# A gated cross-attention and ternary feed-forward layer: who clips w1, and where attention's low half is made

## The chip, the cores and the metric

The kernel runs on one core of a Trainium2 chip. Its engines work side by side, each through its own list of instructions in order, and wait for one another at semaphores: TensorE (PE) multiplies matrices, VectorE (DVE) and ScalarE (ACT) work element by element, GpSimd (POOL) does the same more slowly, and SyncE (SP) issues the transfers. The metric is the device time of one execution in microseconds (us).

## The reference, cut to what matters

Eight sequences of 100 tokens (width 1,024) attend to a context (width 256, causal, 16 heads of 64), then pass through a feed-forward layer (1,024 to 4,096 and back) whose weights are quantised to three values and whose activations to 8 bits.

```python
def weight_quant(w):
    scale = 1.0 / jnp.clip(jnp.mean(jnp.abs(w)), EPS, None)
    return jnp.clip(jnp.round(w * scale), -1.0, 1.0) / scale
def bitlinear(x, w):                    # activation_quant(x): 127 levels per token
    return jnp.einsum('bsd,hd->bsh', xq, wq)
...
x = x + jnp.tanh(g_xattn[0]) * xattn(layernorm(x), ctx_512, Wq, Wkv_expand, Wout)
x = x + jnp.tanh(g_ffn[0]) * ffn(layernorm(x), w1, w2)     # ffn: bitlinear, gelu, bitlinear
```

So w1 (4,096 x 1,024) must be read twice: once for the mean of its magnitudes, once to scale, round and cut it to -1, 0 or 1.

## The kernel before

The attention half runs in slots, one for each of 32 groups (a group is one head for four of the eight sequences). Every engine has its own loop over the slots `s`, so a slot is no fixed time: engines are in different slots at one moment, and semaphores hold them together. Four slots make one pair of heads for all sequences. In even slots TensorE forms two groups' scores (`scores`, lines 1292 to 1316), then projections of a later pair (`project`, K, Q or V by the table `slot_units`, line 202), then it turns one group's probabilities (`turn_p`, line 1318) and weighs V with two groups (`weigh_v`, lines 1327 to 1339). The result of the last lies in PSUM bank 7 as f32 and is stored as two f16 parts: ScalarE makes the high part (line 734), VectorE the low part as the difference (`attn_low`, line 1010), and the next `weigh_v` waits for it (line 1333), since it writes the same bank.

VectorE's slot (lines 1025 to 1059) holds, in order: in even slots the row minima of two groups' scores (`least`, line 1030, which ScalarE's exponentials wait for), the reciprocals of one group's sums (line 1022, which GpSimd's normalisation of line 593 waits for), its share of the tiles rounded in the slot before (`clip_tile`, line 959), in odd slots from 5 the low part, the copies of V out of PSUM (line 955), a scale for the split of a Wq or Wout tile (`scale`), the largest magnitude of the next such tile with a small diagonal mask (`largest`, lines 856 and 858; TensorE's scores wait for the mask), and the low part of a split weight tile (`split_lo`, line 890). ScalarE's slot (lines 705 to 740): four exponentials, its share of the rounded tiles (`sign_tile`, line 663), copies of K and Q, the copy of the turned probabilities (line 728, which `turn_p` and `weigh_v` wait for), the high part, the high part of a split weight (line 644).

w1's second pass lies in slots 15 to 28. GpSimd scales and rounds each 128 x 1,024 tile to int16 (`round_tile`, line 557), two or three tiles a slot after the slot's normalisation; a tile waits for its data and for the clip or sign of the tile four before it, whose int16 buffer it takes (line 556). In the next slot the tile is cut to three values in fp8: by VectorE with min and max (line 962) or by ScalarE with a sign (line 666). `by_dve` (line 342) says which. SP's loads into the four staging buffers wait for the roundings, in one queue with the loads of Wq, Wkv and Wout. w2 is measured in slots 28 to 43 and rounded during the first feed-forward product. After the attention slots come the output projection (`out_proj`, begun in slots 29 to 31 by `HEAD_START`), the second layer norm beside it, the first product with w1 (line 1421), the second with w2 (line 1458).

Of the kernel before, what the change touches and what calls it, by code (L numbers as in the profile page):

```python
# [48 lines left out]
NTILE = FC  # L49
# [15 lines left out]
def flamingo_layer(nc, x_tok, x_t, ctx_t, wq, wkv, wv, wout, w1, w2, g_attn, g_ffn, out_t):  # L65
    with ExitStack() as ctx:
# [138 lines left out]
        for c in range(1, KC):  # L205
            s = 4 * (c - 1)
# [13 lines left out]
        for c in range(1, KC):  # L220
            s = 4 * (c - 1)
# [46 lines left out]
        def score_bank(g):  # L268

            return bank[(3, 4, 6)[g % 3]]  # L270
# [5 lines left out]
        def job_data(job):  # L276

            if job < KC:
                return wq_raw[:, job % 2], wq_p[:, job % 2], wq_in[job % 2], 16 * (job // 2 + 1)
            o = job - KC  # L280
            return wout_raw[:, o % 3], wout_p[:, :, o], wout_in[o % 3], 16 * (o // 3 + 1)
# [31 lines left out]
        def tiles_rounded(s):  # L313

            return [n // (2 * NTILE) * NTILE + n % NTILE for n in tiles_of.get(s, []) if n // NTILE % 2]
# [25 lines left out]

        def by_dve(t):

            return t % 2 == 0

        def quantised(e, t):

# [482 lines left out]
        def _(dve):  # L830
# [21 lines left out]
            def largest(job):  # L852
                raw, _, arrived, value = job_data(job)
                dve.wait_ge(arrived, value)
                v = wm[:, job:job + 1]
                link(nc.vector.tensor_reduce(v, raw, AX.X, ALU.max, apply_absolute_value=True))
                power_below(v)
                nc.vector.tensor_scalar(peak_diag(job), ident_b[:], v, 1.0 / TOP, ALU.mult, ALU.mult)\
                    .then_inc(peaks_made if job < 2 else diag_made, 1)
# [8 lines left out]
            def peak(job, s):  # L868

                dve.wait_ge(scores_done, s + 1 + job // KC)  # L870
                link(nc.vector.tensor_reduce(wg[:, job:job + 1], peak_out(job, s), AX.X, ALU.max))

            def scale(job):
                g = wg[:, job:job + 1]
                if job < 2:
                    find_peak((job, "M", 0), job, 1)
                else:
                    link(nc.vector.tensor_scalar(g.bitcast(I32), g.bitcast(I32), EXPONENT, None, ALU.bitwise_and))
                back = wi[:, NJOB:NJOB + 1]
                if job == KC:  # L880
                    dve.wait_ge(gate_done, 1)
                    link(nc.vector.tensor_scalar(back, back, gt[:, 0:1], None, ALU.mult))
                nc.vector.tensor_scalar(wi[:, job:job + 1], g, -HD ** -0.5 / XN_SCALE if job < KC else back, None,
                                        ALU.mult)
                nc.vector.reciprocal(ws[:, job:job + 1], g).then_inc(ws_done, 1)

            def split_lo(job):
                raw, pair, _, _ = job_data(job)
                dve.wait_ge(w_hi, AT[job] + 1)
                nc.vector.scalar_tensor_tensor(pair[:, 1], raw, ws[:, job:job + 1], pair[:, 0],  # L890
                                               ALU.mult, ALU.subtract).then_inc(w_lo, 1)
# [6 lines left out]
            def v_magnitudes():  # L898
                dve.wait_ge(wv_in, 16)
                link(nc.vector.tensor_reduce(wm[:, NJOB + 1:NJOB + 2], wv_all, AX.X, ALU.max,  # L900
                                             apply_absolute_value=True))
                for r in range(2):
                    last = nc.vector.tensor_scalar(peaks[:, r, :], ident[:], wm[:, NJOB + r:NJOB + r + 1], None,
                                                   ALU.mult)
                last.then_inc(peaks_made, 1)

            def attn_scale():

                find_peak(MAX_V, NJOB, 2)
                g = wg[:, NJOB:NJOB + 1]  # L910
                link(nc.vector.scalar_tensor_tensor(g, g, float(L), wg[:, NJOB + 1:NJOB + 2], ALU.mult, ALU.mult))
                power_below(g)
                link(nc.vector.reciprocal(ws[:, NJOB:NJOB + 1], g))
                nc.vector.tensor_scalar(wi[:, NJOB:NJOB + 1], g, 1.0 / TOP, None, ALU.mult)
                nc.vector.tensor_scalar(ws[:, NJOB:NJOB + 1], ws[:, NJOB:NJOB + 1], TOP, None, ALU.mult)\
                    .then_inc(v_ws, 1)
# [34 lines left out]
            def copy_v(c, half):  # L951
                projected(dve, (c, "V", half))
                if c >= 2:
                    dve.wait_ge(pv_done, 4 * (c - 1))
                nc.vector.tensor_copy(v_rows[:, c % 2, half * HB:(half + 1) * HB, :],
                                      bank[BANK[c, "V", half]][0:S, :].rearrange("p (b f) -> p b f", b=HB))\
                    .then_inc(v_out, 1)

            def clip_tile(t):

                dve.wait_ge(w_int, t + 1)
                nc.vector.tensor_scalar(quantised_tile(t), wint[:, int_slot(t), :].rearrange("p (k m) -> p k m", k=KC),  # L962
                                        1.0, -1.0, ALU.min, ALU.max, saturate=False).then_inc(w_quant, 1)
# [13 lines left out]
            def finish_scale(w):  # L977

                if w == 0:
                    projected(dve, SUM_W1)  # L980
                else:
                    dve.wait_ge(tot_done, 1)
                src = bank[BANK[SUM_W1] if w == 0 else 5]
                link(nc.vector.tensor_scalar(wtot[:, w, 1:2], src[:, 0:1], 1.0 / (F * H), Q_EPS,
                                             ALU.mult, ALU.max))
                link(nc.vector.reciprocal(wtot[:, w, 2:3], wtot[:, w, 1:2]))
                nc.vector.tensor_scalar(wtot[:, w, 3:4], wtot[:, w, 1:2], 1.0 / Q_MAX, None, ALU.mult)\
                    .then_inc(scale_done, 1)
# [21 lines left out]
            def attn_low(q):  # L1010

                dve.wait_ge(attn_out, q + 1)
                c, t = q // 2, slice(q % 2 * HALF, (q % 2 + 1) * HALF)
                nc.vector.scalar_tensor_tensor(attn_T[:, 1, c, t], bank[7][:, 0:HALF], ws[:, NJOB:NJOB + 1],
                                               attn_T[:, 0, c, t], ALU.mult, ALU.subtract).then_inc(attn_lo, 1)

            def invert_sums(g):

                dve.wait_ge(exp_done, g + 1)
                if g >= 2:  # L1020
                    dve.wait_ge(normed, g - 1)
                nc.vector.reciprocal(srcp[:, g % 2, :], ssum[:, g % 2, :]).then_inc(rcp_done, 1)  # L1022


            for s in range(NGROUP):
                for job in peaks_at.get(s, []):
                    peak(job, s)
                for g in (s, s + 1) if s % 2 == 0 else ():
                    dve.wait_ge(scores_done, g + 1)
                    nc.vector.tensor_reduce(least[:, g % 4, :],  # L1030
                                            score_bank(g)[0:S, 0:HALF].rearrange("p (b k) -> p b k", b=HB),
                                            AX.X, ALU.min).then_inc(min_done, 1)
                if s:
                    invert_sums(s - 1)
                for t in tiles_rounded(s - 1):
                    if by_dve(t):
                        clip_tile(t)
                if s >= 5 and s % 2 == 1:
                    attn_low((s - 5) // 2)
                if s == MEAN_SLOT + 1:  # L1040
                    finish_scale(0)
                for c, kind, half in slot_units.get(s, []):
                    if kind == "V":
                        copy_v(c, half)
                if s == 3:
                    attn_scale()
                for job in peaks_at.get(s, []):
                    scale(job)
                if s in job_slot:
                    largest(job_slot[s])  # L1050
                if s == 2:
                    v_magnitudes()
                for job in peaks_at.get(s - 1, []):
                    split_lo(job)
                for n in tiles_of.get(s, []):
                    if n // NTILE % 2 == 0 and abs_by_dve(n // (2 * NTILE) * NTILE + n % NTILE):
                        sum_tile(n)
                if s == MEAN_SLOT - 1:
                    sum_columns(0)
# [119 lines left out]
            for i in range(LAST_PAIR + 1):  # L1179
                t, c = divmod(i, NPAIR)  # L1180
# [376 lines left out]
```

## Time and profile before

| | |
|---|---|
| median of three runs | 470.27 us (470.21 to 474.28) |
| the profiled execution | 470.94 us, span 469.1 us |
| granted TensorE clock, mean over the span | 0.982 |
| busy: PE, DVE, ACT, POOL | 432.8, 291.7, 258.6, 149.4 us (92, 62, 55, 32% of the span) |
| moved by DMA | 92.19 MB |

The span is the time from the first to the last instruction of the profiled execution; some 1.8 us of its time lie outside it. The busy shares are averages over stages that differ: the rounding of w1 beside attention takes from about 121 to 201 us of the span, the output projection from 203 to 281, the two products of the feed-forward layer from 281 to the end. Times in the rows below count from the start of the span. A row of a timeline gives the start, the duration and how often the instruction follows itself; in square brackets stands how long the engine was idle before it and what ended that.

### The profile page before, as it was taken

To read this page: it belongs to the slowest core of one execution; us is meant where nothing else is said; L and a number is where in the kernel's file an instruction comes from. 1 tells how busy PE (TensorE), PEld (TensorE's weight loads), DVE (VectorE), ACT (ScalarE), POOL (GpSimd) and SP (SyncE) were. 2 spreads that over 40 slices of the span, in tenths; PEclk is the share of its full clock that TensorE was granted. 3 is DMA by queue.
4 is the path that set the end of the run, shared out by engine and by line. 5 is a ranking of instruction groups with operands and counts; after the bars stand their busy time and mean duration, and the time that the engine had idled before them with its cause. 6 is when DMAs were issued, how large, how long until landed. Compare 5 with 4: busy or idle time off the path is not lost.

```text
span 469.1 us, 8059 instructions
## 1 busy us (share of the span) xinstructions
PE 432.8 (92%) x2948; PEld 265.5 (57%) x2948; DVE 291.7 (62%) x590; ACT 258.6 (55%) x583; POOL 149.4 (32%) x145
## 2 busy tenths in 40 slices
PE   4849999999988798798999999999998999999996
PEld 2736657676756474655556665445443466655553
DVE  1697895869798989852224825788787683222222
ACT  1844889776567667876177864687667540000000
POOL 1220112111466575830000020678658760000000
PEclk9978999999999999998999999999999999999999
DMA  8981599993387677788189723559997992001101
GB/s 217 236 300 45 195 319 340 332 356 123 119 305 265 255 241 236 249 322 331 70 291 306 254 72 112 184 167 247 211 209 212 261 168 77 35 35 38 53 36 38
DMA packets 51808, 92.19 MB, mean 197 GB/s; under 512 B 29720, under 2 KB 31768, under 8 KB 51640
## 3 DMA queue, kind: packets, MB, share of 16 engines
q1 hardware_dynamic: 51768, 91.67, 62.4%
q8 instruction: 24, 0.39, 0.3%
q14 instruction: 16, 0.13, 0.1%
HBM read 81.82 MB, written 3.28 MB: 181 GB/s over the span
## 4 chain that ended last, share of the span: by engine, by line
PE 54%; DVE 13%; POOL 10%; issue 9%; DMA 8%; ACT 3%; SPq 2%; POOLq 0%; ACTq 0%; DVEq 0%
PE pair L1249 21%; PE pair L1458 19%; POOL region_i L557 7%; PE pair L1421 4%; DMA region_w<-x_tok 3%; DMA stage<-w 3%; PE pair L1281 2%; POOL region_q L593 2%; PE bank L1336 2%; DMA region_h<-region_c 1%; ACT region_aw L782 1%; POOL region_i L577 1%; DVE h_part L1128 1%; DVE region_w L962 1%; PE pair L1275 1%
## 5 line engine op out<-in xcount | busy, mean ns | idle before, releaser
L1421 PE MATMUL pair<-region_w,region_q 128*128 128x512 fp8e4 (+1 forms) x448 | 88.1, 379 | 1.8 <-ACT region_aw L782 1.8
L557 POOL TENSOR_SCALAR region_i<-stage,wtot 128x1024 int16<-128x1024 f32 x64 | 74.6, 1175 | 45.7 <-DVE region_w L962 26.4
L1249 PE MATMUL pair<-region_x,region_w 128*128 128x400 f16 x384 | 70.4, 335 | 2.5 <-DVE region_w L890 2.4
L1249 PE MATMUL pair<-region_aw 128*128 128x400 f16 x384 | 68.5, 338 | 0.7 <-ACT region_h L655 0.7
L593 POOL TENSOR_TENSOR region_q<-region_q,srcp 100x400 f32<-100x400 f32 x32 | 31.7, 989 | 110.8 <-DVE srcp L1022 110.8
L1421 PEld LDWEIGHTS pair<-region_w,region_q 128*128 128x128 bf16 (+1 forms) x448 | 38.8, 98 | 47.8 <-ACT region_aw L782 2.9
L1249 PEld LDWEIGHTS pair<-region_x,region_w 128*128 128x128 f16 x384 | 36.1, 98 | 31.6 <-issue 6.1
L1249 PEld LDWEIGHTS pair<-region_aw 128*128 128x128 f16 x384 | 37.7, 99 | 28.2 <-issue 2.7
L678 ACT ACTIVATE region_i<-stage 128x1024 bf16<-128x1024 f32 x45 | 47.8, 1062 | 7.5 <-DMA stage<-w 5.6
L1217 DVE TENSOR_TENSOR region_q<-pair,region_q 128x384 f32<-128x384 f32 (+1 forms) x16 | 9.2, 574 | 60.4 <-PE pair L1458 58.2
L1458 PE MATMUL pair<-region_aw,region_w 128*128 128x416 bf16 x256 | 45.2, 339 | 0.0
L1458 PE MATMUL pair<-region_h,region_w 128*128 128x384 bf16 x256 | 42.8, 326 | 0.0
L1128 DVE TENSOR_REDUCE h_part<-region_aw 128x1 f32<-128x1024 f32 x25 | 30.3, 1213 | 15.5 <-ACT region_aw L782 15.5
L962 DVE TENSOR_SCALAR region_w<-region_i 128x1024 fp8e4<-128x1024 int16 x32 | 36.9, 1161 | 3.6 <-POOL region_i L557 3.5
L713 ACT ACTIVATE region_q<-bank,least 100x100 f32<-100x100 f32 x84 | 27.7, 350 | 20.2 <-DVE least L1030 20.2
L1458 PEld LDWEIGHTS pair<-region_aw,region_w 128*128 128x128 fp8e4 x256 | 25.0, 98 | 19.9
L666 ACT ACTIVATE region_w<-region_i 128x1024 fp8e4<-128x1024 int16 x32 | 33.6, 1062 | 1.6 <-POOL region_i L557 1.6
L577 POOL TENSOR_SCALAR region_i<-region_aw,row 128x1024 int16<-128x1024 f32 x25 | 30.8, 1243 | 11.4 <-DVE region_c L1165 6.5
L782 ACT ACTIVATE region_aw<-pair,row 128x1024 f32<-128x1024 f32 x25 | 27.7, 1110 | 11.7 <-PE pair L1421 11.7
L1458 PEld LDWEIGHTS pair<-region_h,region_w 128*128 128x128 fp8e4 x256 | 24.9, 98 | 16.2 <-issue 0.4
L1275 PE MATMUL pair<-region_c,region_w 128*128 128x400 f32 x64 | 26.3, 558 | 6.1 <-DMA region_w<-wkv 6.1
L1281 PE MATMUL pair<-region_w,region_c 128*100 128x128 f32 x256 | 29.9, 275 | 0.4 <-ACT region_h L659 0.4
(166 smaller groups left out, 632.5 us busy)
## 6 DMA issues: line engine op xcount, KB each, us to landing
stage<-w SPq DMA_DIRECT2D x120, 512.0 KB, 4.9
region_w<-wq SPq DMA_DIRECT2D x8, 512.0 KB, 4.3
region_w<-wout SPq DMA_DIRECT2D x8, 512.0 KB, 3.8
region_x<-x_t SPq DMA_DIRECT2D x4, 800.0 KB, 7.4
region_w<-x_tok SPq DMA_DIRECT2D x8, 384.0 KB, 13.5
region_w<-wkv SPq DMA_DIRECT2D x8, 256.0 KB, 4.7
out_t<-region_q SPq DMA_DIRECT2D x8, 208.0 KB, 1.9
out_t<-region_q SPq DMA_DIRECT2D x8, 192.0 KB, 1.9
```

Source lines behind the costliest of these rows:

```text
L557: nc.gpsimd.tensor_scalar(wint[:, int_slot(t), :], stage_tile(n), wtot[:, p // 2, 2:3], 0.0, ALU.mult, ALU.add).then_inc(w_int, 1)
L577: nc.gpsimd.tensor_scalar(hint[:, c % 2], h_rows[:, t % 2, c, :], row[:, 8, t:t + 1], 0.0, ALU.mult, ALU.add).then_inc(h_int, 1)
L593: nc.gpsimd.tensor_tensor(sm[:, g % NSM], sm[:, g % NSM], srcp[:, g % 2, :].to_broadcast([S, HB, S]), ALU.mult).then_inc(normed, 1)
L666: nc.scalar.activation(quantised_tile(t), wint[:, int_slot(t), :].rearrange("p (k m) -> p k m", k=KC), ACT.Sign, saturate=False).then_inc( ...
L678: nc.scalar.activation(wint[:, 0, :].bitcast(BF16), stage_tile(n), ACT.Abs, accum_out=wsum[:, p // 2, i:i + 1]).then_inc(abs_done, 1)
L782: nc.scalar.activation(h_rows[:, t % 2, c, :], pair[i % 2][:, :], ACT.Gelu, scale=row[:, 6, t:t + 1])\
L962: nc.vector.tensor_scalar(quantised_tile(t), wint[:, int_slot(t), :].rearrange("p (k m) -> p k m", k=KC), 1.0, -1.0, ALU.min, ALU.max, sat ...
L1128: last = nc.vector.tensor_reduce(h_part[:, t % 2, c:c + 1], h_rows[:, t % 2, c, :], AX.X, ALU.max, apply_absolute_value=True)
L1249: last = nc.tensor.matmul(out, wk[a], xk[b], start=(k == first and n == 0), stop=(k == final and n == 2))
L1281: last = nc.tensor.matmul(out[0:S, b * P:(b + 1) * P], ctx_sb[:, k, n * S:(n + 1) * S], w[:, LC + k, :], start=(k == 0), stop=(k == LC - 1))
L1421: last = nc.tensor.matmul(out[g * REST:g * REST + w, :], x, w1_q[:, j:j + 4, kk, :], start=(kk == 0), stop=(kk == KC - 1))
L1458: last = nc.tensor.matmul(bank[(2 + u) % 4][:, 0:(CUT, WIDE)[half]], w2_q[:, o, kk, :], hq[half][:, kk, :], start=(kk == 0), stop=(kk == F ...
```

## The change

It does two things. `by_dve` gives VectorE each third tile of w1 (11 of 32 in place of 16) and ScalarE all others (21 in place of 16); w2's tiles go by turns as before. And in VectorE's odd slots `attn_low` moves from its place after the clips to a place after the splits, ahead only of `sum_tile`.

```diff
         def by_dve(t):

-            return t % 2 == 0
+            return t % (3 if t < NTILE else 2) == 0
...
                 for t in tiles_rounded(s - 1):
                     if by_dve(t):
                         clip_tile(t)
-                if s >= 5 and s % 2 == 1:
-                    attn_low((s - 5) // 2)
                 if s == MEAN_SLOT + 1:
                     finish_scale(0)
...
                 for job in peaks_at.get(s - 1, []):
                     split_lo(job)
+                if s >= 5 and s % 2 == 1:
+                    attn_low((s - 5) // 2)
                 for n in tiles_of.get(s, []):
```

Slot by slot, w1's tiles that VectorE clips (the slot after they are rounded) were 0 and 2 in slot 16, 4, 6 and 8 in slots 17 to 19, 10 and 12 in slot 20, 14, 16 and 18 in slots 21 to 23, 20 and 22 in slot 24, and 24, 26, 28 and 30 in slots 25 to 28. They become 0, 3, 6, 9 and 12 in slots 16 to 20, none in 21, 15, 18, 21, 24 and 27 in slots 22 to 26, none in 27, and 30 in slot 28.

## Rows read from the trace of the kernel before

**Rows 1.** Busy time of each engine by stage: us, (instructions), clock, DMA share, GB/s.
```profile
67.00:128.00 61.00, 60.92 (x524) 43.31 (x525) 47.32 (x105) 46.37 (x153) 13.53 (x15) 1.00 0.72 260
128.00:200.00 72.00, 60.34 (x514) 41.80 (x513) 67.03 (x117) 51.41 (x148) 48.37 (x41) 0.98 0.75 258
203.00:277.00 74.00, 72.44 (x490) 44.40 (x491) 28.21 (x69) 49.66 (x103) 4.52 (x7) 0.98 0.69 243
220.00:222.00 2.00, 2.00 (x8) 0.91 (x7) 0.56 (x1) 2.00 (x4) 0.00 (x0) 0.50 0.30 88
```

**Rows 2.** TensorE's timeline: V weighed in slots 12, 16, 20; first output projection.
```profile
108.14 0.91 PE L1336 MATMUL bank<-region_q,region_h 100*64 100x100 f32 x16
...
128.90 0.91 PE L1336 MATMUL bank<-region_q,region_h 100*64 100x100 f32 x16
...
154.04 0.91 PE L1336 MATMUL bank<-region_q,region_h 100*64 100x100 f32 x16
...
203.15 1.18 PE L1249 MATMUL pair<-region_aw 128*128 128x400 f16 x6 [0.74 <-ACT region_h L655]
```

**Rows 3.** VectorE by line, 128 to 200 us: busy, mean ns | idle before.
```profile
L962 DVE TENSOR_SCALAR region_w<-region_i 128x1024 fp8e4<-128x1024 int16 x15 | 21.9, 1478 | 3.5 <-POOL region_i L557 3.5
```

**Rows 4.** VectorE's timeline: clips in slots 16, 17, 24 and 27.
```profile
129.21 4.11 DVE L962 TENSOR_SCALAR region_w<-region_i 128x1024 fp8e4<-128x1024 int16 x2
...
135.48 0.66 DVE L962 TENSOR_SCALAR region_w<-region_i 128x1024 fp8e4<-128x1024 int16 x1
...
181.12 4.11 DVE L962 TENSOR_SCALAR region_w<-region_i 128x1024 fp8e4<-128x1024 int16 x2
...
193.96 2.43 DVE L962 TENSOR_SCALAR region_w<-region_i 128x1024 fp8e4<-128x1024 int16 x1 [1.33 <-POOL region_i L557]
```

**Rows 5.** GpSimd's timeline: a normalisation, two roundings, and a later run of three.
```profile
129.38 1.20 POOL L593 TENSOR_TENSOR region_q<-region_q,srcp 100x400 f32<-100x400 f32 x1 [4.28 <-DVE srcp L1022]
130.57 2.21 POOL L557 TENSOR_SCALAR region_i<-stage,wtot 128x1024 int16<-128x1024 f32 x2
...
136.84 3.30 POOL L557 TENSOR_SCALAR region_i<-stage,wtot 128x1024 int16<-128x1024 f32 x3
```

**Rows 6.** VectorE's timeline: the minima that open slots 16, 20, 24 and 28.
```profile
128.16 1.06 DVE L1030 TENSOR_REDUCE least<-bank 100x4 f32<-100x400 f32 x2
...
154.68 0.57 DVE L1030 TENSOR_REDUCE least<-bank 100x4 f32<-100x400 f32 x1
...
180.06 0.57 DVE L1030 TENSOR_REDUCE least<-pair 100x4 f32<-100x400 f32 x1
...
199.46 1.04 DVE L1030 TENSOR_REDUCE least<-bank 100x4 f32<-100x400 f32 x2
```

**Rows 7.** VectorE's timeline: slot 15, masks of slots 16 and 17, splits of 17 and 25.
```profile
120.53 0.64 DVE L1014 SCALAR_TENSOR_TENSOR region_aw<-bank,ws,region_aw 128x400 f16<-128x400 f32 x1 [1.70 <-ACT region_aw L734]
...
123.11 0.69 DVE L955 COPY region_h<-pair 100x512 f32<-100x512 f32 x1 [0.88 <-PE pair L1281]
...
135.22 0.26 DVE L858 TENSOR_SCALAR region_d<-ident_b,wm 128x128 bf16<-128x128 bf16 x1
...
138.22 1.97 DVE L858 TENSOR_SCALAR region_d<-ident_b,wm 128x128 bf16<-128x128 bf16 x1
140.10 1.27 DVE L890 SCALAR_TENSOR_TENSOR region_aw<-region_w,ws,region_aw 128x1024 f16<-128x1024 f32 x1
...
186.82 3.41 DVE L890 SCALAR_TENSOR_TENSOR region_aw<-region_w,ws,region_aw 128x1024 f16<-128x1024 f32 x1
```

**Rows 8.** ScalarE's timeline: a sign and a split's high part, slot 16.
```profile
130.05 1.07 ACT L666 ACTIVATE region_w<-region_i 128x1024 fp8e4<-128x1024 int16 x1
...
133.73 1.15 ACT L644 ACTIVATE region_aw<-region_w,ws 128x1024 f16<-128x1024 f32 x1 [0.94 <-DVE ws L885]
```

**Rows 9.** Waits, 128 to 200 us: us in total, times, longest.
```profile
ACT region_q L713 <- DVE least L1030: 20.8, 6, 4.5
...
PE bank L1323 <- ACT region_q L728: 5.3, 5, 1.8
```

## The prediction

> **What bounds the kernel now.** I read the stage table first. In the early slots (67 to 128 us) TensorE is busy 60.9 of 61 us, VectorE 47.3. In the stretch where w1 is rounded beside attention (128 to 200 us) VectorE is busy 67.0 of 72 us and TensorE only 60.3 [rows 1]. TensorE's own list shows what that costs: the weighing of V that ends a head pair's four slots recurs after 20.8 us while TensorE leads, and after 25.1 us once the rounding has begun [rows 2]. VectorE's minimum search, which opens each even slot, keeps the same beat: 26.5, 25.4 and 19.4 us between slots 16, 20, 24 and 28 [rows 6]. So from slot 16 to slot 28 VectorE's order sets the pace, until the first output projection starts at 203.15 us behind ScalarE's copy of the last q [rows 2]; from there TensorE is busy 72.4 of 74 us [rows 1], and whatever is won before it moves the end by as much.
>
> Why VectorE is full: the fifteen clips of this stretch take 21.9 us, 1.48 each [rows 3], but one that nothing blocks takes 0.66 [rows 4]. The difference is GpSimd. The two clips of an even slot take 4.11 us together, at slot 16 and again, the last of three times, at slot 24 [rows 4]. The first runs at once; GpSimd's normalisation, issued 0.17 us later, waits for it, and then its two roundings follow without a gap to 132.78 us [rows 5]. The second clip ends 0.54 us after that: it stood blocked for GpSimd's whole run. The peak mask of line 858 and the split of line 890 suffer alike: 1.97 against 0.26 us, 3.41 against 1.27 [rows 7]. So I reckon with a block that lasts for GpSimd's run.
>
> The Trainium skill (SBUF — State Buffer, section "Who interferes with whom") puts it otherwise: whoever issues first holds the shared ports for that one instruction. By this the second clip would have waited for the normalisation alone. The rows show it waiting through three instructions of GpSimd; what the rule would give is rival D.
>
> **The change part by part.** Of w1's 32 tiles VectorE clips 11 where it clipped 16, ScalarE takes five signs more. Going through the slots, tiles 2, 10 and 22 leave the double clips of slots 16, 20 and 24; slots 21 and 27 lose their only clip (14 and 28); the others clip another tile of the same slot or the same one. No DMA is issued anew and none moves; only what SP's loads wait for comes at another time. Nothing changes for w2.
>
> *Slot 15, plus 0.55.* Today the low half (0.64 us, of which the next instruction overlaps about 0.1) starts after 1.70 us of idle time, and VectorE still waits 0.88 us for V afterwards [rows 7]. At the end of the slot it has no such cover: slot 16 opens 0.55 us later. The earlier odd slots end ahead of TensorE, which is busy throughout [rows 1]; there I cost the move at nothing. If that cover is short, each costs up to 0.55.
>
> *Slots 16 and 17, minus 1.9.* One clip instead of two saves 4.11 - 0.66 = 3.45. The next thing on VectorE that GpSimd can block is the mask of line 858. It is asked for 135.22 - 133.32 = 1.90 us after the last clip, and GpSimd's run lasts until 132.78 - 129.87 = 2.91 us after the first clip [rows 4, 5, 7]: 1.0 is given back. In slot 17 the mask waits for the end of the three-tile run (136.84 + 3.30 = 140.14 [rows 5]; it ends at 140.19 [rows 7]) whatever stands before it. Until now the low half ran inside that wait; moved to the end, it costs 0.55 openly. -3.45 + 1.0 + 0.55 = -1.9.
>
> *Slots 18 and 19, plus 0.4.* Tile 9, clipped in place of 8, is rounded one instruction (1.1) later, but clip 8 stood behind that very rounding, so the end is the same. Slot 19 has two splits of line 890, and a split can be caught by a rounding as that of slot 25 is (3.41 us [rows 7]); whether one more is caught or one less costs up to one rounding of 1.1 either way. I take plus 0.4, because the low half no longer separates the two engines' work there.
>
> *Slots 20 and 21, minus 2.4.* As before -3.45 + 1.0; then slot 21 has no clip, the run that blocks its mask starts earlier, by 0.66 less the 0.1 to 0.2 that the normalisation needs to start: -0.5; the low half plus 0.55.
>
> *Slots 22 and 23, plus 0.5*, as slots 18 and 19 (-1.1 to 1.1).
>
> *Slots 24 to 28, minus 0.5.* Here 3.45 goes, and in slot 27 an idle 1.33 and a clip of 2.43 us [rows 4]: 7.2 in all. Little of it should reach the end. TensorE waits 5.3 us on ScalarE's copies of the turned p in this stretch [rows 9], and the new signs of tiles 22 and 28 stand ahead of two of those copies. The rounding of tile 27 waits for a sign, the split of slot 25 for ScalarE's high half. Bounds: -4 (most of those waits vanish) to +2.1 (two signs of 1.07 [rows 8] in TensorE's path); I take -0.5, since both engines are then at their limit.
>
> *ScalarE.* Five signs of 1.07 us [rows 8] are 5.4 us. In slots 16, 20 and 24 ScalarE idles 0.94 us ahead of its split, for a scale that VectorE makes after the clips [rows 8]; the scale now comes 3.45 earlier and the sign fits there. The one in slot 21 fits into the wait for the next minimum, of which there are 20.8 us [rows 9], as far as that shrinks by less than it. Without that cover each costs up to 1.07. GpSimd's rounding waits for the clip or sign four tiles back, and its normalisation of the next slot stands behind it; only tile 27 looks to come before its sign.
>
> *TensorE's wait for the low half.* The weighing of V in an even slot waits for the low half of the slot before. By the old timetable that low half would end just before slot 20's minimum at 154.68, about 154.4, and the weighing starts at 154.04 [rows 2, 6]: 0.4 late. Behind it on TensorE stand the next projection and the turning of p; for them ScalarE waits, then VectorE. As long as VectorE is the later one this is hidden, and I cost it at nothing; bounds 0 and 0.4 for each of six.
>
> Sum: 0.55 - 1.9 + 0.4 - 2.4 + 0.5 - 0.5 = -3.35, say -3.3. The profiled execution took 470.94 us, of which 469.1 is span; it should become 467.6. The median of the runs, 470.27, lies 0.7 below it, so I forecast **467.0**. The clock leaves some room: with TensorE busy throughout, the granted clock was 0.50 (1.2 GHz, its lower level) in 220 to 222 us [rows 1]. That can come, go or double, at about 1 to 2 us each.
>
> **Rivals.**
> *A. The stall only changes hands.* Masks and splits take over the place of the clips behind GpSimd's runs, and each slot ends when GpSimd does. For it: 1.97 and 3.41 us [rows 7]. Against it: in slot 16 only 1.0 of 3.45 can come back. Time: 470.3, between 469 and 471.5.
> *B. VectorE stops being the bound.* Then TensorE's beat returns: 25.1 - 20.8 = 4.4 us in the first cycle and about as much in the second, some 0.5 in the third: -9.3, so 461. For it: removals of 3 x 3.45 + 0.6 + 3.8 = 14.7 us. Against it: three masks and three splits per cycle can still be blocked.
> *C. The low half holds TensorE.* The low half now comes after everything else of its slot. Six weighings wait, and with them projections, scores and minima. It decides once the low half ends later than TensorE's projection of the even slot: 0.55 uncovered plus 0.4 wait in six slots is 5.7 us, so 476. For it: the 0.4 above; against: VectorE itself starts those slots earlier.
> *D. GpSimd lets VectorE in after each instruction.* A removed clip then frees its own 0.66 and the normalisation's 0.85 or so (1.20 with its wait of about 0.35 [rows 5]), 1.5 instead of 3.45 - 1.0, in two of the terms: -3.35 + 2 x 0.95 = -1.45, so 468.8. For it: the clip of slot 27 lost only 2.43 - 0.66 = 1.8 [rows 4]; against: 4.11 three times. This is what the skill's section above would make of it.
>
> **How the numbers follow.** 1% is 4.7 us, about what can be told from no change. The forecast has 0.50, with its own range 464.5 to 469.5 from the bounds of slots 18 to 28; a quarter of that, 0.12, lies below 465.6. A has 0.17, D 0.05, B 0.18, C 0.10, of which 0.08 lies over 475. Faster by over 1%: 0.12 + 0.18 + 0.02 of luck with the clock = 0.32; slower 0.08; within 1% 0.60. The range 462 to 471.5 leaves out C and nearly half of B.
>
> **What would show it.** Right: eleven clips of w1 with none of 4.11 us; the mask of slot 16 at about 1.3 us instead of 0.26; VectorE's minima of slots 20, 24 and 28 some 1, 2.8 and 3.3 us earlier than 154.68, 180.06 and 199.46, and the first output projection near 199.8. Wrong: TensorE's cycle at 21 us from slot 16 on (B), or its weighing of V released by the low half with idle time of over 0.5 us in every even slot (C). The slots 24 to 28 are where I trust the sum least.

## The result, and the profile after

The change makes the kernel faster: the median is 463.7 us (460.49 to 465.19, six runs) against 470.24 us for the kernel before on the same chip, a ratio of 0.9845 with a 95% interval of 0.9813 to 0.9876. The forecast was 467.0 with a range of 462 to 471.5: the direction and the place were right, but the forecast gain of 3.3 us was about half of the measured one. The profiled execution took 462.88 us (span 461.1, before 469.1); sums below are made against the two profiled executions, one of each kernel.

The stage table shows what each engine gained and lost. Columns: stretch, its length, then busy us of PE, PE's weight loads, DVE, ACT, POOL, the granted clock, DMA share, GB/s.

```profile
128.00:200.00 72.00, 66.61 (x569) 45.98 (x568) 59.66 (x120) 62.48 (x177) 51.23 (x43) 0.98 0.82 285
180.00:184.00 4.00, 4.00 (x27) 2.50 (x26) 3.25 (x7) 3.88 (x15) 4.00 (x3) 0.58 0.88 252
203.00:277.00 74.00, 72.59 (x489) 44.16 (x487) 27.60 (x71) 46.63 (x83) 6.69 (x8) 1.00 0.67 235
```

In 128 to 200 us VectorE falls from 67.03 to 59.66, ScalarE rises from 51.41 to 62.48 and TensorE from 60.34 to 66.61 [rows 1]: VectorE is no longer the engine that is nearly always busy. (The stretch also holds 4 us more of the output projection than before, so not all of TensorE's 6.3 comes from denser slots.) The dip of the clock that stood at 220 us is gone; another stands at 180 to 184 us (0.58 over that stretch, between the two levels of 1.2 and 2.4 GHz).

TensorE's timeline, weighing V in slots 16, 20, 24 and 28 (line 1336), and one wait for the turned p (line 1323); start, duration, and in brackets the idle time before and what ended it:

```profile
128.97 0.91 PE L1336 MATMUL bank<-region_q,region_h 100*64 100x100 f32 x16
...
151.27 0.91 PE L1336 MATMUL bank<-region_q,region_h 100*64 100x100 f32 x16 [0.22 <-DVE region_aw L1014]
...
174.02 0.91 PE L1336 MATMUL bank<-region_q,region_h 100*64 100x100 f32 x16 [1.00 <-DVE region_aw L1014]
...
179.27 0.52 PE L1323 MATMUL bank<-ident,region_q 100*100 100x100 f32 x4 [2.71 <-ACT region_q L728]
...
195.13 0.91 PE L1336 MATMUL bank<-region_q,region_h 100*64 100x100 f32 x16
195.97 3.22 PE L1249 MATMUL pair<-region_aw 128*128 128x400 f16 x18
```

In the kernel before, V was weighed in slots 24 and 28 at:

```profile
180.30 0.91 PE L1336 MATMUL bank<-region_q,region_h 100*64 100x100 f32 x16
...
201.50 0.91 PE L1336 MATMUL bank<-region_q,region_h 100*64 100x100 f32 x16
```

The three cycles of four slots take 22.3, 22.75 and 21.1 us. They took 25.1, 26.3 and 21.2, and a cycle took 20.8 while TensorE led [rows 2]: TensorE gains in the first two cycles and next to nothing in the third. The output projection starts at 195.97 instead of 203.15. The wait for the low half that the forecast named is there (0.22 and 1.00 us), in two of seven weighings.

VectorE's clips, 128 to 200 us (busy us, mean ns | idle before and what ended it):

```profile
L962 DVE TENSOR_SCALAR region_w<-region_i 128x1024 fp8e4<-128x1024 int16 x11 | 11.3, 1029 | 6.0 <-POOL region_i L557 6.0
```

Eleven clips take 11.3 us where fifteen took 21.9 [rows 3]: a quarter fewer, and each 30% shorter. The timelines of VectorE and GpSimd, put together in order of time, show where (slots 16 to 21, a clip and a split of slot 23, and the minima that open slots 22, 24 and 28 at 161.38, 174.04 and 192.19):

```profile
128.78 1.05 DVE L1030 TENSOR_REDUCE least<-bank 100x4 f32<-100x400 f32 x2
129.83 0.66 DVE L962 TENSOR_SCALAR region_w<-region_i 128x1024 fp8e4<-128x1024 int16 x1
130.00 1.20 POOL L593 TENSOR_TENSOR region_q<-region_q,srcp 100x400 f32<-100x400 f32 x1 [6.33 <-DVE srcp L1022]
131.19 2.21 POOL L557 TENSOR_SCALAR region_i<-stage,wtot 128x1024 int16<-128x1024 f32 x2
132.40 1.05 DVE L858 TENSOR_SCALAR region_d<-ident_b,wm 128x128 bf16<-128x128 bf16 x1
...
134.80 2.21 POOL L557 TENSOR_SCALAR region_i<-stage,wtot 128x1024 int16<-128x1024 f32 x2
135.64 1.42 DVE L858 TENSOR_SCALAR region_d<-ident_b,wm 128x128 bf16<-128x128 bf16 x1
137.77 1.47 POOL L557 TENSOR_SCALAR region_i<-stage,wtot 128x1024 int16<-128x1024 f32 x1 [0.76 <-DMA stage<-w]
139.21 0.57 DVE L1030 TENSOR_REDUCE least<-pair 100x4 f32<-100x400 f32 x1
...
143.87 1.33 DVE L962 TENSOR_SCALAR region_w<-region_i 128x1024 fp8e4<-128x1024 int16 x1 [2.18 <-POOL region_i L557]
...
147.94 0.25 DVE L858 TENSOR_SCALAR region_d<-ident_b,wm 128x128 bf16<-128x128 bf16 x1
...
148.98 2.51 POOL L557 TENSOR_SCALAR region_i<-stage,wtot 128x1024 int16<-128x1024 f32 x1 [1.30 <-ACT region_w L666]
149.30 1.28 DVE L890 SCALAR_TENSOR_TENSOR region_aw<-region_w,ws,region_aw 128x1024 f16<-128x1024 f32 x1
151.29 0.57 DVE L1030 TENSOR_REDUCE least<-bank 100x4 f32<-100x400 f32 x1
...
157.56 1.67 DVE L858 TENSOR_SCALAR region_d<-ident_b,wm 128x128 bf16<-128x128 bf16 x1
160.32 1.12 POOL L557 TENSOR_SCALAR region_i<-stage,wtot 128x1024 int16<-128x1024 f32 x1 [1.14 <-DMA stage<-w]
161.38 1.05 DVE L1030 TENSOR_REDUCE least<-bank 100x4 f32<-100x400 f32 x2
...
164.94 1.61 DVE L962 TENSOR_SCALAR region_w<-region_i 128x1024 fp8e4<-128x1024 int16 x1 [1.08 <-POOL region_i L557]
...
171.20 2.13 DVE L890 SCALAR_TENSOR_TENSOR region_aw<-region_w,ws,region_aw 128x1024 f16<-128x1024 f32 x1
174.04 0.57 DVE L1030 TENSOR_REDUCE least<-pair 100x4 f32<-100x400 f32 x1
...
192.19 1.04 DVE L1030 TENSOR_REDUCE least<-bank 100x4 f32<-100x400 f32 x2
```

No clip of 4.11 us is left [rows 4], and what stands blocked in its place is shorter: the mask of slot 16 takes 1.05 us. GpSimd's three roundings of slot 17, which ran as one of 3.30 us before [rows 5], now come as two (to 137.01), a pause of 0.76 us for data, and a third; the mask of line 858 ends at 137.06, in that pause. So it goes again in slot 21 (1.14 us for data at 160.32), and in slot 19 a pause of 1.30 us for a sign leaves the second split free (1.28 us). The block works the other way too: the rounding that comes after this pause takes 2.51 us in place of some 1.1, behind VectorE's two splits. In the kernel before, the clip, the mask and the second split of slot 19 were:

```profile
145.35 1.60 DVE L962 TENSOR_SCALAR region_w<-region_i 128x1024 fp8e4<-128x1024 int16 x1 [1.08 <-POOL region_i L557]
...
150.47 0.79 DVE L858 TENSOR_SCALAR region_d<-ident_b,wm 128x128 bf16<-128x128 bf16 x1
...
152.37 2.14 DVE L890 SCALAR_TENSOR_TENSOR region_aw<-region_w,ws,region_aw 128x1024 f16<-128x1024 f32 x1
```

GpSimd's waits for data and signs, and two of TensorE's, in 128 to 200 us of the changed kernel:

```profile
POOL region_i L557 <- DMA stage<-w: 3.1, 5, 1.1
PE bank L1323 <- ACT region_q L728: 3.1, 3, 2.7
POOL region_i L557 <- ACT region_w L666: 1.3, 1, 1.3
PE bank L1336 <- DVE region_aw L1014: 1.2, 2, 1.0
```

(Total us, times, longest.) Before, GpSimd waited for data twice, 1.3 us in all (both in slot 19), and never for a sign.

### The profile page after: what moved, and what is told of

Same layout as the page of the kernel before. It is cut to its first block, busy times and chain, and to the rows that moved or that the text cites. A ratio compares the mean times of both kernels' runs of the same rounds, so it can differ in the third digit from the quotient of the medians.

```text
span 461.1 us, 8059 instructions
## 1 busy us (share of the span) xinstructions
PE 432.1 (94%) x2948; PEld 265.7 (58%) x2948; DVE 280.1 (61%) x585; ACT 263.4 (57%) x588; POOL 150.7 (33%) x145
## 4 chain that ended last, share of the span: by engine, by line
PE 63%; DVE 13%; DMA 7%; ACT 6%; issue 4%; POOL 3%; SPq 3%; ACTq 0%; POOLq 0%; DVEq 0%
PE pair L1249 23%; PE pair L1458 19%; PE pair L1421 7%; PE pair L1281 4%; DMA region_w<-x_tok 4%; DMA stage<-w 3%; PE bank L1336 2%; POOL region_i L557 2%; PE bank L1323 2%; DVE h_part L1128 2%; ACT region_aw L782 1%; DVE region_w L890 1%; PE bank L1313 1%; SPq L477 1%; PE pair L1275 1%
## 5 line engine op out<-in xcount | busy, mean ns | idle before, releaser
L557 POOL TENSOR_SCALAR region_i<-stage,wtot 128x1024 int16<-128x1024 f32 x64 | 77.3, 1218 | 46.9 <-DVE region_w L962 25.5
L1421 PE MATMUL pair<-region_w,region_q 128*128 128x512 fp8e4 (+1 forms) x448 | 89.6, 384 | 1.2 <-ACT region_aw L782 1.1
L1249 PE MATMUL pair<-region_x,region_w 128*128 128x400 f16 x384 | 71.7, 339 | 2.0 <-DVE region_w L890 1.6
L1249 PE MATMUL pair<-region_aw 128*128 128x400 f16 x384 | 66.8, 333 | 0.0
L593 POOL TENSOR_TENSOR region_q<-region_q,srcp 100x400 f32<-100x400 f32 x32 | 30.2, 944 | 102.9 <-DVE srcp L1022 102.9
L1249 PEld LDWEIGHTS pair<-region_aw 128*128 128x128 f16 x384 | 37.1, 98 | 26.3
L666 ACT ACTIVATE region_w<-region_i 128x1024 fp8e4<-128x1024 int16 x37 | 38.5, 1069 | 1.6 <-POOL region_i L557 1.6
L1275 PE MATMUL pair<-region_c,region_w 128*128 128x400 f32 x64 | 25.3, 542 | 5.6 <-DMA region_w<-wkv 5.6
L1281 PEld LDWEIGHTS pair<-region_w,region_c 128*100 128x100 f32 x256 | 28.3, 167 | 2.2 <-ACT region_h L659 1.1
```

Source lines behind the costliest of these rows:

```text
L557: nc.gpsimd.tensor_scalar(wint[:, int_slot(t), :], stage_tile(n), wtot[:, p // 2, 2:3], 0.0, ALU.mult, ALU.add).then_inc(w_int, 1)
L593: nc.gpsimd.tensor_tensor(sm[:, g % NSM], sm[:, g % NSM], srcp[:, g % 2, :].to_broadcast([S, HB, S]), ALU.mult).then_inc(normed, 1)
L666: nc.scalar.activation(quantised_tile(t), wint[:, int_slot(t), :].rearrange("p (k m) -> p k m", k=KC), ACT.Sign, saturate=False).then_inc( ...
L1249: last = nc.tensor.matmul(out, wk[a], xk[b], start=(k == first and n == 0), stop=(k == final and n == 2))
L1275: last = nc.tensor.matmul(out[:, 0:HALF], w[:, k, :], ctx_sb[:, k, t], start=(k == 0), stop=(k == LC - 1))
L1281: last = nc.tensor.matmul(out[0:S, b * P:(b + 1) * P], ctx_sb[:, k, n * S:(n + 1) * S], w[:, LC + k, :], start=(k == 0), stop=(k == LC - 1))
```

## The experiments

One number orders them: the time between VectorE's minima that open slots 16 and 28, by stretches of slots. The last column is the difference of the whole run to the kernel before, from the ratio and that kernel's median.

| kernel | 16-18 | 18-20 | 20-22 | 22-24 | 24-28 | sum, us | ratio (95%) | whole run, us |
|---|---|---|---|---|---|---|---|---|
| before | 13.64 | 12.88 | 13.63 | 11.75 | 19.40 | 71.30 | | |
| after | 10.43 | 12.08 | 10.09 | 12.66 | 18.15 | 63.41 | 0.9845 (0.9813 to 0.9876) | -7.3 |
| e1 clips only | 10.27 | 13.47 | 9.65 | 12.34 | 18.53 | 64.26 | 0.9846 (0.9821 to 0.9871) | -7.3 |
| e2 low half only | 14.19 | 12.83 | 14.18 | 12.30 | 19.72 | 73.22 | 1.0053 (1.0029 to 1.0078) | +2.5 |
| e3 eleven, paired | 13.83 | 12.78 | 13.83 | 12.29 | 19.70 | 72.43 | 1.0042 (1.0022 to 1.0061) | +2.0 |
| e4 thirteen, single | 9.44 | 13.45 | 10.45 | 12.74 | 18.89 | 64.97 | 0.9888 (0.9856 to 0.9919) | -5.3 |
| e6 low half before splits | 9.86 | 13.44 | 10.07 | 12.60 | 18.91 | 64.88 | 0.9877 (0.9850 to 0.9905) | -5.8 |
| f1 before, GpSimd gives way | 10.65 | 12.49 | 10.68 | 12.19 | 21.02 | 67.03 | 0.9921 (0.9894 to 0.9947) | -3.7 |
| f2 after, GpSimd gives way | 9.54 | 13.87 | 9.31 | 12.90 | 17.45 | 63.07 | 0.9830 (0.9794 to 0.9867) | -8.0 |
| g1 after, short loads | 11.52 | 12.08 | 10.07 | 13.17 | 18.13 | 64.97 | 0.9861 (0.9838 to 0.9884) | -6.5 |
| h1 after, five buffers | 9.63 | 13.75 | 10.08 | 12.69 | 17.93 | 64.08 | 0.9871 (0.9842 to 0.9900) | -6.1 |
| h2 after, whole runs | 11.53 | 14.27 | 11.18 | 14.26 | 19.54 | 70.78 | 1.0009 (0.9985 to 1.0033) | +0.4 |
| h3 before, whole runs | 13.65 | 14.26 | 13.65 | 14.27 | 21.37 | 77.20 | 1.0168 (1.0140 to 1.0196) | +7.9 |
| h4 clips only, gives way | 9.66 | 13.47 | 9.66 | 12.58 | 18.28 | 63.65 | 0.9848 (0.9809 to 0.9887) | -7.2 |

The sum less that of before agrees with the last column within 2.0 us in every row: these twelve slots are where most of the time goes. (The slots are read from one profiled execution, the ratio from several runs of each.)

### Which half of the change

**e1, the clips alone**, `attn_low` in its old place:

```diff
-            return t % 2 == 0
+            return t % (3 if t < NTILE else 2) == 0
```

> VectorE clips each third tile of w1; the low half stays in its old place. Theory 1 (blocking: the second clip of an even slot stood behind GpSimd's whole run, and its removal is the gain): 462 to 465 us, nearly all of the change's gain, no clip of 4.11 us, the minimum of slot 28 at 192 to 194 us. Theory 2 (balance: five clips fewer, wherever they were): the same. Theory 3 (the moved low half, which lets masks and splits come sooner, is the gain): 468 us or more.

Measured 462.93 us, as the whole change. **e2, the move of the low half alone**:

> The clips stay as before (each second tile); only the low half moves to the end of the odd slot. Theory 1: no gain, 470 to 473 us, clips of 4.11 us still there, the minimum of slot 16 some 0.6 us later. Theory 2: the same. Theory 3: 464 to 467 us.

Measured 473.55 us, 0.55 above the expected range: the move by itself costs 2.5 us, and the stretches 16-18, 20-22 and 22-24 take 0.55 us longer each. Everything that was won came from the clips. Beside them the move costs nothing that can be told: e1 and the full change have the same ratio.

### The number of clips, or the pairs

**e3** has eleven clips too, but chosen so that slots 16, 20 and 24 keep two; **e4** has thirteen, one in each slot (the low half moved in both, as in the change):

```diff
-            return t % 2 == 0
+            return t in (0, 2, 6, 8, 10, 12, 16, 20, 22, 26, 30) if t < NTILE else t % 2 == 0    # e3
+            return t in (0, 3, 6, 9, 12, 14, 15, 18, 22, 24, 27, 29, 30) if t < NTILE else t % 2 == 0    # e4
```

> Eleven clips of w1 on VectorE as in the change, but in the old pairs: tiles 0 and 2 in slot 16, 10 and 12 in slot 20, 20 and 22 in slot 24, and 6, 8, 16, 26, 30; the low half at the end. Theory 1 (blocking): the three pairs take some 4.1 us each, most of the gain is lost, 467 to 470 us. Theory 2 (balance): eleven clips are eleven, 463 to 464 us. Theory 3 (low half): 464 to 466 us.

> Thirteen clips on VectorE, one in each slot from 16 to 28 and never two; nineteen signs on ScalarE; the low half at the end. Theory 1 (blocking): what counts is that no slot has two, so 462 to 465 us as the change. Theory 2 (balance): three of five clips moved, so about three fifths of the gain, 465.5 to 467 us. Theory 3 (low half): 463 to 465 us.

Measured 472.99 and 465.58 us. VectorE's first pair in e3's timeline (those of slots 20 and 24, at 158.26 and 184.39, take 4.11 us too):

```profile
131.66 4.11 DVE L962 TENSOR_SCALAR region_w<-region_i 128x1024 fp8e4<-128x1024 int16 x2
```

With the pairs back the gain is gone, with as few clips as the change has. The time even lies above the 467 to 470 us that theory 1 expected, next to e2's, which has the low half in the same place and all sixteen clips: the five clips fewer won next to nothing. With no pair and two clips more than the change (e4), 5.3 us of the gain are there. That time lies between the ranges of theory 1 (to 465) and theory 2 (from 465.5) and does not decide between them; e3 does. A lighter VectorE is not the cause; the second clip of a pair is.

### Is the second clip blocked by GpSimd's run?

**f1** leaves the clips as they were, and lets GpSimd wait, ahead of the first of the two roundings, until the pair is clipped:

```diff
+                if t in (3, 13, 23):
+                    quantised(pool, t - 1)
```

> The kernel before, with all sixteen clips and the old low half; only GpSimd's first rounding of slots 16, 20 and 24 (tiles 3, 13, 23) waits until the second clip of the pair is done. If a blocked VectorE instruction waits for GpSimd's whole run (theory 1), the pairs take 2.0 to 2.2 us in place of 4.11, GpSimd loses 0.6 us each time, and the time falls to 464 to 468 us. If VectorE were let in after each instruction of GpSimd (rival D), the pairs would hardly change: 470 to 472 us.

Measured 467.09 us, 3.7 us faster than before by one wait added ahead of three roundings. The timeline, slot 16:

```profile
131.14 1.92 DVE L964 TENSOR_SCALAR region_w<-region_i 128x1024 fp8e4<-128x1024 int16 x2
131.31 1.20 POOL L595 TENSOR_TENSOR region_q<-region_q,srcp 100x400 f32<-100x400 f32 x1 [4.27 <-DVE srcp L1024]
133.23 2.22 POOL L559 TENSOR_SCALAR region_i<-stage,wtot 128x1024 int16<-128x1024 f32 x2 [0.72 <-DVE region_w L964]
```

(The added lines shift the numbers by two.) The pair takes 1.92 us in place of 4.11: the second clip now waits for the normalisation alone. What the roundings had cost is the difference, 2.19, and they take 2.21. In the kernel before the block did last through all three instructions. The three pairs together free 6.6 us, and less than that reaches the end: slots 24 to 28 take 1.6 us longer than before, where a clip of slot 25 now stands 4.62 us.

**e6** puts the low half between mask and splits, to see whether its place in the slot matters beside the clips:

> The changed kernel with the low half between the mask and the splits of the odd slot. If what the end of the slot costs is TensorE's wait for the low half (1.00 us at slot 24, 0.22 at slot 20), that wait goes and the time is 462 to 463.5 us; if the later splits cost as much (TensorE's first q projection waits for one), no change, 463 to 464.5.

Measured 464.8 us, above both ranges. Its interval overlaps the change's: no better, and not clearly worse.

**f2** takes the changed kernel and adds waits of the same kind where masks and splits still stood blocked:

```diff
+                if t in (6, 16):
+                    pool.wait_ge(w_lo, AT[KC + (2 if t == 6 else 4)] + 1)
+                if t == 14:
+                    pool.wait_ge(diag_made, DIAG_AT[KC - 1])
```

> The changed kernel; GpSimd's roundings of tiles 6 and 16 wait for the split of slots 17 and 21, that of tile 14 for the mask of slot 20. Theory 1: mask and split of slots 17 and 21 no longer blocked (0.26 and 1.27 us, where the masks took 1.42 and 1.67), the minima of slots 18 and 22 some 0.8 us earlier each, 460.5 to 462.5 us. Rival: GpSimd's later roundings come back as later clips and signs, 463 to 466 us.

Measured 462.87 us, between the two ranges. Slots 16-18, 20-22 and 24-28 gain 0.9, 0.8 and 0.7, slots 18-20 lose 1.8; the mask of slot 21 still takes 1.67 us, since only that of slot 20 came free (0.25). What is still blocked is worth little by itself. **h4** is e1 with these waits (tile 14 waits for the mask of slot 20, as in f2, not 21):

> Third-tile clips with the low half of PV in its old place, and GpSimd's roundings of tiles 6 and 16 waiting for the splits of slots 17 and 21, that of tile 14 for the mask of slot 21: the two edits that measured best, together. If the low half's move costs nothing beside the clips (theory: it was hidden or repaid), 462.3 to 463.3 us; if it costs its 0.55 us per slot, 460.5 to 462 us.

Measured 463.8 us, above both ranges and no better than either. No version tried is clearly faster than the change.

### What became of the give-backs

The forecast had let masks and splits inherit the block. They inherited less, at the places where GpSimd's runs are interrupted, by late data or late signs. **g1** makes the data early (second-pass loads of w1 carry 8 of 1,024 columns, which leaves out most of w1's data), **h1** makes signs irrelevant (a fifth int16 buffer, so that a rounding waits for the clip or sign five tiles back), **h2** does both:

```diff
-            return t % 4 if t < NTILE else (0, 1, 4)[t % 3]
+            return t % 5 if t < NTILE else (0, 1, 4)[t % 3]                         # h1, h2, h3
...
-                sp.dma_start(stage_tile(n), (w1, w2)[p // 2][tile_of(k) if p % 2 else k])\
+                m = 8 if p == 1 else H                                              # g1, h2, h3
+                sp.dma_start(stage_tile(n)[:, 0:m], (w1, w2)[p // 2][tile_of(k) if p % 2 else k][:, 0:m])\
...
-                elif 4 <= t < NTILE:
-                    quantised(pool, t - 4)
+                elif 5 <= t < NTILE:                                                # h1, h2, h3
+                    quantised(pool, t - 5)
```

**h3** does both to the kernel before.

> The changed kernel; the second-pass loads of w1 carry 8 of 1,024 columns, so that GpSimd never waits for them (most of w1's rounding is then of stale data). Theory (what I missed: late data broke GpSimd's runs, and masks and splits got in at the gaps): with runs whole again the mask of slot 17 takes 2.2 us or more in place of 1.42, the splits of slot 19 are caught, and the time is no better, 463 to 466 us. Rival (late data was a cost): 459 to 462 us.

> The changed kernel with the fifth buffer alone, data complete: no sign holds GpSimd any more, late data still do (slots 17 and 21). Theory 'broken runs': the split of slot 19 is caught (1.28 becomes some 2.1), the other breaks stay: 463.7 to 465.2 us. Rival: a deeper buffer only takes waits away, so 462.5 to 463.7 us.

> The changed kernel with the same two edits (most of w1's data left out again): the ground on which the forecast's sum was made, GpSimd's runs whole in slots 17, 19 and 21. Theory 'broken runs gave the second half of the gain': the masks of slots 17 and 21 are blocked for the whole run (about 2.5 and 2.8 us instead of 1.42 and 1.67), the second split of slot 19 is caught again (2.1 instead of 1.28); slots 16 to 24 then take some 42.5 us instead of 45.3 less than that only by the clips, that is about 3 us more than in the changed kernel; 466 to 467.5 us, and 3 to 4 us below the control, as the forecast's sum had it (-3.35). Rival 'the clips give the whole gain by themselves, whatever GpSimd's runs do': 463 to 464.2 us, 6 to 7.5 us below the control.

> The kernel before, with nothing left that can break GpSimd's runs of roundings: a fifth buffer for the rounded w1 tiles (so that a rounding waits for the clip or sign five tiles back, not four) and second-pass loads of w1 that carry 8 of their 1,024 columns (this leaves out most of w1's data). Control for the next kernel. The before kernel had only two such breaks in its trace (1.13 and 0.18 us, both in slot 19), so both theories expect little: 469 to 472 us against 470.2.

Measured: g1 464.12, h1 464.39, h2 471.17, h3 478.96 us. Each edit alone brings back the one block that its interruption had broken, as expected. In g1 the mask of slot 17 takes 2.51 us (1.42 in the changed kernel), and the stretch 16-18 grows by 1.09:

```profile
136.29 2.51 DVE L859 TENSOR_SCALAR region_d<-ident_b,wm 128x128 bf16<-128x128 bf16 x1
...
166.66 3.52 DVE L963 TENSOR_SCALAR region_w<-region_i 128x1024 fp8e4<-128x1024 int16 x1 [1.07 <-POOL region_i L558]
```

In h1 the second split of slot 19 is caught (2.13 us, 1.28 in the changed kernel), and the stretch 18-20 grows by 1.67:

```profile
150.54 2.13 DVE L890 SCALAR_TENSOR_TENSOR region_aw<-region_w,ws,region_aw 128x1024 f16<-128x1024 f32 x1
...
167.03 1.61 DVE L962 TENSOR_SCALAR region_w<-region_i 128x1024 fp8e4<-128x1024 int16 x1 [1.07 <-POOL region_i L557]
```

Either edit alone costs only some 1 us in all, within the intervals, since the other interruption stays (in g1 GpSimd waits 1.69 us for a sign in slot 19, where the splits stay free against the expectation, and 1.15 for a sign in slot 21, where data had been late). Both together make the changed kernel 7.7 us slower (the difference of the ratios, 0.0164) and the one before 7.9. VectorE and GpSimd got no more work: GpSimd merely waits for data and signs no longer. Two other things changed with it: the short loads take most of the traffic away (285 GB/s in 128 to 200 us of the changed kernel, 83 in g1, 65 in h2), and the granted clock in that stretch is 0.95 in h2 and 0.93 in h3, against 0.98. The timeline of VectorE and GpSimd in h2 (lines shifted by one):

```profile
134.48 3.30 POOL L558 TENSOR_SCALAR region_i<-stage,wtot 128x1024 int16<-128x1024 f32 x3
135.33 2.51 DVE L859 TENSOR_SCALAR region_d<-ident_b,wm 128x128 bf16<-128x128 bf16 x1
...
144.65 3.53 DVE L963 TENSOR_SCALAR region_w<-region_i 128x1024 fp8e4<-128x1024 int16 x1 [2.17 <-POOL region_i L558]
...
159.93 3.31 POOL L558 TENSOR_SCALAR region_i<-stage,wtot 128x1024 int16<-128x1024 f32 x3
160.53 2.76 DVE L859 TENSOR_SCALAR region_d<-ident_b,wm 128x128 bf16<-128x128 bf16 x1
...
169.00 4.62 DVE L963 TENSOR_SCALAR region_w<-region_i 128x1024 fp8e4<-128x1024 int16 x1 [1.08 <-POOL region_i L558]
```

and in h3:

```profile
145.64 2.21 POOL L558 TENSOR_SCALAR region_i<-stage,wtot 128x1024 int16<-128x1024 f32 x2
146.79 4.62 DVE L963 TENSOR_SCALAR region_w<-region_i 128x1024 fp8e4<-128x1024 int16 x1 [1.07 <-POOL region_i L558]
147.82 0.85 POOL L594 TENSOR_TENSOR region_q<-region_q,srcp 100x400 f32<-100x400 f32 x1
148.65 3.74 POOL L558 TENSOR_SCALAR region_i<-stage,wtot 128x1024 int16<-128x1024 f32 x3
```

In h2 the masks of slots 17 and 21 take 2.51 and 2.76 us, as expected for whole runs, against 1.42 and 1.67 in the changed kernel: 1.09 each is what the interruption was worth. But three expectations missed. The times were to be 466 to 467.5 us (h2) and 469 to 472 (h3), and are 471.17 and 478.96. The second split of slot 19 was to be caught in h2 and was not (another instruction, the clip ahead of it, was: 3.53 us). And the change's gain on this ground, h3 to h2, is 7.5 us (5.8 to 9.2, the two intervals taken as independent), not the 3 to 4 that I expected: so large a gain is what the rival expected, by which the clips give all of it whatever GpSimd's runs do, though the rival's time (463 to 464.2) missed too. The kernel before loses as much as the changed one: its clips of slots 19 and 23 take 1.60 and 1.61 us, and 4.62 each in h3.

## What held in the prediction, and which step failed

**What held.** The cause: a second clip that stands blocked for GpSimd's whole run (e3, f1), 3.45 us a pair, of which f1 shows the two roundings' part, 2.19. The clips bring the gain and the low half none (e1, e2). The mask of slot 16 took over 0.8 us of it (forecast 1.0). VectorE's minima of slots 20, 24 and 28 came earlier (by 3.4, 6.0 and 7.3 us, where 1, 2.8 and 3.3 were forecast), ScalarE's five signs don't hold TensorE (its waits for the copies of p fell from 5.3 us [rows 9] to 3.1), and the wait for the low half is small, 1.2 us in all. Rival A (the stall only changes hands) is out by e1. Rival D's price for the pair (only the normalisation is in the way) is what f1 makes of it by a wait, and not what the kernel before did. Rival C is out; alone, as e2, the low half costs 2.5 us, not 5.7. Rival B came true in part: cycles of 22.3 and 22.75 us where 25.1 and 26.3 had been, but not 20.8; the third, at 21.2, had little to win (rival B had put the second at about the first one's length).

**What failed**, by the sum's steps (forecast, measured between the minima):

- *Slots 16 and 17:* -1.9, measured -3.2. The failed step is "in slot 17 the mask waits for the end of the three-tile run". Brought forward by the shorter slot 16, GpSimd ran into data that had not come, and the mask got through in the pause: 1.42 us and not 2.5. With the data early and nothing else changed (g1) the mask takes 2.51, and this stretch gives -2.12 against the kernel before, close to the forecast; with the runs whole (h2 less h3) it gives -2.12 as well.
- *Slots 18 and 19:* +0.4, measured -0.8. The clip of tile 9 was to end where that of tile 8 had; it ends 5.99 us after the slot's minimum, and that of tile 8 ended after 5.15. That was more than repaid: the mask takes 0.25 us instead of 0.79 and the second split 1.28 instead of 2.14. I had taken the worse end for the split; a late sign held GpSimd, and the split ran free. Without the wait for the sign (h1) the split takes 2.13, and the stretch gives +0.9.
- *Slots 20 and 21:* -2.4, measured -3.5; whole, -2.47. The same step as in slot 17: the mask takes 1.67 us, and 2.76 with whole runs.
- *Slots 22 and 23:* +0.5, measured +0.9 (a split blocked, 2.13 us); whole, 0.0.
- *Slots 24 to 28:* -0.5, measured -1.25; whole, -1.83. Of the bounds -4 to +2.1 I had taken a value too near zero.

Of -3.9 forecast for these slots against -7.9 measured, 4.0 was missing: 1.3, 1.2 and 1.1 in the first three stretches, -0.4 in the fourth and 0.75 in the last. The failed step, the two masks that were to wait for a whole run, stands for 1.09 twice, a little over half of it. The rest is in the sizes of the other terms. The whole-run pair does not reproduce -3.3 as its total: its slots give -6.4 and its runs -7.5. On that ground the terms of slots 16, 17, 20 and 21 come out as forecast (-4.6 against -4.3), and all that is missing lies in slots 18, 19 and 22 to 28 (-1.8 against +0.4). So the interruptions explain the miss in the two mask terms, and do not explain the size of the whole gain; what sets the terms of slots 22 to 28 stays open.

*Slot 15*, +0.55, can't be judged: the minimum of slot 16 came 0.62 later, as forecast, but in e1, without the move, it comes at 129.98, later still; over all kernels it starts between 128.16 and 131.35 us. The granted clock moved too, by about as much as the forecast allowed: the dip at 220 us [rows 1] went (sixty matmuls of the output projection took 12.00 us around it, and take 10.31 now), and one at 180 us came, after TensorE had idled 2.71 us for the turned p. What that one costs no run shows.

The section of the Trainium skill that the forecast weighed (SBUF — State Buffer, "Who interferes with whom") has the block last for one instruction. The runs show more than that: three back to back in the kernel before. They also show less than the "whole run" that I put in its place: the clip in h3, caught behind a rounding, a normalisation and two more roundings, got in ahead of the last rounding, which nothing held.

## What to carry to other kernels

Where VectorE's short instructions take several times their length, look for what GpSimd runs at that moment, and count the uninterrupted run and not one instruction; then either leave no VectorE instruction to fall into it, or have GpSimd wait for it, which won 3.7 us in the kernel before, and nothing that can be told where the pairs were already gone (f2, h4). When a stall is taken away, ask not only who inherits it but whether the blocker itself, now earlier, runs into a wait of its own. And don't take an idle GpSimd for a loss: a deeper buffer and short, early loads together made both kernels some 1.6% slower.

## What the hardware showed that I had not expected

A single clip of 0.66 us stood for up to 4.62 us (f1, h2, h3), longer than any single one in the kernel before (2.43). A block is not simply passed on between two instructions of GpSimd: the clip of the first tile rounded in slot 18, asked for some 0.04 us after that rounding, got in behind the next rounding and ahead of the normalisation in the kernel before (1.60 us), although GpSimd made no pause there, and in h3, asked for at the same distance, it did not (4.62 us). The loads have a part in it. Two pairs of runs differ in them alone, and in both the clip of slot 23, asked for at that same distance, becomes longer with the short loads: 1.61 us in the changed kernel and 3.52 in g1, 1.61 in h1 and 4.62 in h2. Whether early data or the lighter traffic does it, and how, stays open; no run here separates the two.
